# A graph network: the last tile of two groups in 32 by GpSimd gathers instead of ScalarE's single-row transfers

### What does this kernel compute?

```python
for l in range(3):
    h = emb                              # for l > 0 normalised over the nodes, times gamma, plus beta
    x_i, x_j = h[dst], h[src]
    hk = relu(concat([x_i, x_j], 1) @ linA_w[l].T + linA_b[l])
    w = sigmoid(hk @ linB_w[l].T + linB_b[l])
    prop = segment_sum(w * x_j, dst, 6250)
    emb = relu(concat([h, prop], 1) @ lin_w[l].T + lin_b[l])
return emb @ final_w.T + final_b
```

### What does the change do?

The two lanes of single rows go, with their buffer, semaphores and row-number loads; all groups gather four tiles into the eight common buffers, and the waits count whole groups throughout. The rest is as it was.

```diff
-ROWS = 8
-FAR = {19: 0}
-NEAR = {3: 1}
...
-        def slot(k0, off):
-
-            return Grows[:, off % U, :, :] if lane(k0, off) is None else lone[:, lane(k0, off), :, :]
...
-        mp = dict(ahead=True, rows=all_landed, window=window_landed, offsets=offsets_landed, **mp_sems)
+        mp = dict(ahead=True, rows=rows_landed, window=window_landed, offsets=offsets_landed, **mp_sems)
...
                 def layer_gather(k0, off):
-                    tiles = T if lane(k0, off) is None else T - 1
                     freed = (mp["agg"], km + k0 + (off - U + 1)) if reached(k0, off, U) else None
-                    gather(T1, slot(k0, off), tiles, off, kl + k0 + GR, freed)
+                    gather(T1, Grows[:, off % U, :, :], T, off, kl + k0 + GR, freed)
...
-                        act.wait_ge(*gathers_landed(stage, k0, off + LOOKAHEAD - U))
+                        act.wait_ge(*rows_landed(stage, k0, off + LOOKAHEAD - U))
...
-                def eight_rows(n, part):
-
-                    lo = ROWS * part
-                    act.load(act_regs, lone_ids[:, P * n + lo:P * n + lo + ROWS])
-                    for m, reg in enumerate(act_regs):
-                        node = act.snap(reg, min_val=0, max_val=N - 1)
-                        act.dma_start(lone[lo + m:lo + m + 1, n, T - 1, :],
-                                      T1[bass.ds(node, 1), :]).then_inc(rows_in[n][l // 2], 16)
...
-                def step(k0, off, stop=V, rows=True):
+                def step(k0, off, stop=V):
                     if reached(k0, off, U - LOOKAHEAD):
                         idx_ahead(l + 1, k0, off, stop)
                     if reached(k0, off, 1) and off - 1 < stop:
                         gate_of(k0, off - 1)
-                    if rows:
-                        lone_rows(k0, off)
...
-                    for landed in done["rows"](l + 1, k0, off):
-                        dve.wait_ge(*landed)
+                    dve.wait_ge(*done["rows"](l + 1, k0, off))
```

More of the change, by code:

```diff
@@ L110, in gnn_kernel @@
     BODIES = NG // V
-    LANES = len(FAR) + len(NEAR)
-    assert NG == BODIES * V + U and V == 2 * P // ROWS and (BODIES * V + max(NEAR) + 1) * GE <= E
+    assert NG == BODIES * V + U
     GR = -(-E // GE)
@@ L224, in gnn_kernel @@
         gate = sb("gate", [P, 4, T])
-        lone = acc[:, 1, 0:LANES * T * TW].rearrange("p (k t c) -> p k t c", k=LANES, t=T)
-        lone_ids = acc[0:1, 1, LANES * T * TW:LANES * (T * TW + P)].bitcast(I32)
         selP = PS[7][:, :].rearrange("p (b c) -> p b c", b=4)
@@ L332, in gnn_kernel @@
         gathered = [sem(f"gathered{n}") for n in range(U)]
-        rows_in = [[sem(f"rows_in{n}_{m}") for m in range(2)] for n in range(LANES)]
-        act_ids_in = sem("act_ids_in")
         win_in = [sem(f"win_in{n}") for n in range(4)]
@@ L357, in offsets_landed @@
             return offs_in[off // 4 % 2], 2 * k0 + (stage * 2 * NG + 16 * (off // U + 1))
[L359 to L363, removed]
-        def slot(k0, off):
-            return Grows[:, off % U, :, :] if lane(k0, off) is None else lone[:, lane(k0, off), :, :]
[L369 to L395, removed]
-        mp = dict(ahead=True, rows=all_landed, window=window_landed, offsets=offsets_landed, **mp_sems)
+        gat = dict(ahead=True, rows=rows_landed, window=window_landed, offsets=offsets_landed, **gat_sems)
+        mp = dict(ahead=True, rows=rows_landed, window=window_landed, offsets=offsets_landed, **mp_sems)
         x_total = sem("x_total")
@@ L408, in one_by_one @@
         def one_by_one(sems, w):
-            return dict(ahead=False, rows=lambda stage, k0, off: [(x_rows, w * 64 + 64)],
+            return dict(ahead=False, rows=lambda stage, k0, off: (x_rows, w * 64 + 64),
                                    window=lambda stage, k0, off: (x_win, w * 32 + 32),
@@ L944, in idx_ahead @@
                     if reached(k0, off, U - LOOKAHEAD):
-                        act.wait_ge(*gathers_landed(stage, k0, off + LOOKAHEAD - U))
+                        act.wait_ge(*rows_landed(stage, k0, off + LOOKAHEAD - U))
                     elif stage > 0 and off + LOOKAHEAD < REST:
-                        act.wait_ge(*gathers_landed(stage - 1, LAST, off + LOOKAHEAD))
+                        act.wait_ge(*rows_landed(stage - 1, LAST, off + LOOKAHEAD))
                     elif stage > 0:
-                        act.wait_ge(*gathers_landed(stage - 1, LAST - U, off + LOOKAHEAD) if stage == 1 else
-                                    gathers_landed(stage - 1, LAST - V, V - U + off + LOOKAHEAD))
+                        act.wait_ge(*rows_landed(stage - 1, LAST - U, off + LOOKAHEAD))
                     copy_idx(k0, off + LOOKAHEAD)
@@ L1005, in _ @@
             node_steps(act, NT // 2, ((0, ln_block), (7, ln_sqrt), (10, ln_to_x1), (10, ln_to_h)), BL)
-            act_regs = [act.alloc_register(f"act_row{n}") for n in range(ROWS)]
             for l in range(L):
@@ L1095, in _ @@
                 for off in range(REST + 1):
-                    step(LAST, off, REST, off == 0)
+                    step(LAST, off, REST)
                 with extra_windows(act, l + 1) as at:
@@ L1623, in mp_hidden @@
                                     PS[off % 2][:, :].rearrange("p (t c) -> p t c", t=T),
-                                    slot(k0, off)[:, :, D:2 * D], ALU.add).then_inc(done["hidden"], 1)
+                                    Grows[:, off % U, :, D:2 * D], ALU.add).then_inc(done["hidden"], 1)
                 def mp_logit(k0, off, done=mp):
@@ L1794, in gat_sjT @@
                     pe.wait_ge(done["mx"], k0 + (off - 1))
-                for landed in done["rows"](0, k0, off):
-                    pe.wait_ge(*landed)
+                pe.wait_ge(*done["rows"](0, k0, off))
                 for t in range(T):
@@ L1935, in mp_agg @@
                     for t in range(T):
-                        i = mm(PS[2 + off % 2][:, 0:W], slot(k0, off)[:, t, 0:D], selw[:, off % 4, W * t:W * t + W],
+                        i = mm(PS[2 + off % 2][:, 0:W], Grows[:, off % U, t, 0:D], selw[:, off % 4, W * t:W * t + W],
                                start=(t == 0), stop=(t == T - 1))
```

### What did one profiled run look like?

How to read it: one execution, slowest core, us unless ns; L and a number is a source line. 1 busy time by engine, 2 the same in 40 slices (tenths; PEclk the granted TensorE clock), 3 DMA queues, 4 the chain that set the end, 5 groups by cost and what they waited for, 6 DMA issues and landing times.

```text
span 11769.4 us, 161181 instructions
## 1 busy us (share of the span) xinstructions
PE 4617.8 (39%) x26703; PEld 4043.1 (34%) x26704; DVE 4873.8 (41%) x25807; ACT 1355.1 (12%) x5175; POOL 5888.4 (50%) x6246
## 2 busy tenths in 40 slices
PE   4555555555633333333343333333334333333333
PEld 3444444444532222222232222222223222222223
DVE  4555555555633333333343333333334333333334
ACT  2222222222310000000010000000001000000001
POOL 4444444444355555555545555555554555555554
PEclk5555555555555555555555555555555555555555
DMA  4222222222233333333333333333333333333333
GB/s 118 85 85 84 84 85 85 85 84 83 80 111 91 92 92 90 91 93 90 92 112 93 92 91 91 92 91 91 92 92 112 93 90 92 92 90 91 92 91 88
DMA packets 638368, 1078.97 MB, mean 92 GB/s; under 512 B 323785, under 2 KB 398441, under 8 KB 637197
## 3 DMA queue, kind: packets, MB, share of 16 engines
q0 software_dynamic: 296832, 810.95, 23.8%
q1 hardware_dynamic: 305500, 247.79, 7.0%
q10 hardware_dynamic: 35156, 12.72, 0.5%
HBM read 1025.41 MB, written 45.47 MB: 91 GB/s over the span
## 4 chain that ended last, share of the span: by engine, by line
ACTq 41%; issue 31%; another core or an unknown queue 11%; DVE 7%; PE 5%; ACT 4%; DVEq 1%; DMA 0%; POOL 0%; SPq 0%; POOLq 0%
ACTq L1049 27%; ACTq L1048 7%; ACTq L1046 4%; ACT gate L1040 3%; PE ps L1836 2%; DVE junk L1278 1%; PE ps L1825 1%; PE ps L1833 1%; ACT idx L902 1%; ACTq L1039 1%; ACTq L902 1%; DVEq L1240 0%; ACTq L1054 0%; DVE tt L1403 0%
## 5 line engine op out<-in xcount | busy, mean ns | idle before, releaser
L804 POOL DMA_INDIRECT G<-mp_rows,idx x4404 | 4163.7, 945 | 4067.1 <-ACT idx L902 2581.9
L1936 PE MATMUL ps<-selw,G 128*128 128x32 f32 x8808 | 2077.5, 400 | 4712.8 <-DVE selw L1642 3858.5
L1936 PEld LDWEIGHTS ps<-selw,G 128*128 128x128 f32 x8808 | 1960.5, 328 | 4973.9 <-issue 4699.6
L1642 DVE TENSOR_TENSOR selw<-ps,gate 128x128 f32<-128x128 f32 x1173 | 341.6, 291 | 4840.7 <-ACT gate L1040 4309.1
L804 POOL DMA_INDIRECT G<-gat_rows,idx x1564 | 1479.6, 946 | 1578.9 <-ACT idx L902 860.5
L902 ACT COPY idx<-idx_all 128x4 int32 (+1 forms) x1568 | 300.0, 192 | 7660.7 <-issue 7660.7
L1633 DVE SCALAR_TENSOR_TENSOR junk<-pen,ps 128x128 f32<-128x128 f32 x4692 | 1057.5, 278 | 0.1
L1622 DVE TENSOR_TENSOR pen<-ps,G 128x512 f32<-128x512 f32 x1101 | 751.5, 683 | 287.1 <-issue 286.3
L1926 PE MATMUL ps<-awin,ring 96*128 96x128 bf16 x4692 | 718.2, 308 | 273.0 <-issue 141.7
L1606 DVE TENSOR_TENSOR ring<-ring,ps 96x512 bf16<-96x512 bf16 x1173 | 793.8, 677 | 61.4 <-ACT acc L1036 61.4
L1825 PE MATMUL ps<-sel,ex 128*4 128x32 f32 x3128 | 230.3, 238 | 1431.5 <-DVE tt L1403 1431.5
(11 more groups left out here) (205 smaller groups left out, 5521.5 us busy)
## 6 DMA issues: line engine op xcount, KB each, us to landing
acc<-mp_rows ACTq DMA_DIRECT2D x9216, 1.0 KB
ring<-rel_dst SPq DMA_DIRECT2D x294, 384.0 KB
G<-mp_rows,idx POOLq DMA_INDIRECT x4404
ring<-rel_dst SPq DMA_DIRECT2D x98, 512.0 KB
awin<-mp_dst_rows SPq DMA_DIRECT2D x1173, 24.0 KB
G<-gat_rows,idx POOLq DMA_INDIRECT x1564
mp_rows<-acc SPq DMA_DIRECT2D x36, 512.0 KB, 3.0
mp_dst_rows<-acc SPq DMA_DIRECT2D x36, 384.0 KB
```

The costliest lines, as they stand in the source:

```text
L804: pool.indirect_dma_start(out=to[:, t, :], out_offset=None, in_=table, in_offset=bass.IndirectOffsetOnAxis(ap=idx[:, T * u + t:T * u + t + ...
L1936: i = mm(PS[2 + off % 2][:, 0:W], slot(k0, off)[:, t, 0:D], selw[:, off % 4, W * t:W * t + W], start=(t == 0), stop=(t == T - 1))
```

### How fast was the old version?

| | |
|---|---|
| measured, median of 3 | 11761.91 us (11759.5 to 11764.78) |
| profiled execution, time / span | 11771.23 / 11769.4 us |
| granted TensorE clock, mean | 0.509 |
| TensorE / VectorE busy | 4617.8 us (39%) / 4873.8 us (41%) |
| ScalarE / GpSimd busy | 1355.1 us (12%) / 5888.4 us (50%) |
| DMA, mean | 92 GB/s |
| chain that ended last | ScalarE's DMA queue 41%, issue 31% |
| of 50 us from 3350 us on (message layer 1) | TensorE 17.39, VectorE 19.80, ScalarE 3.15, GpSimd 26.09 us busy |

### What did the forecast say?

ScalarE was taken to bound the message layers at 7.05 us a group, then GpSimd at 5.00; 2.05 us a group saved makes 2360 us, 11762 - 2360 = 9400, plus a little for loop turns: 9420 us, range 9330 to 9600.

### Did it help?

New time over old: 0.8937, so faster.

The changed kernel takes 10505.94 us (median of 8 runs, 10501.13 to 10520.42), the kernel before 11757.9 us on the same chips; ratio 0.8937, interval 0.8927 to 0.8947. That is 1252 us less, about half of the 2360 us of the sum, and outside the predicted 9330 to 9600 us. All but the first of them are single executions, and the kernel before itself varied by 0.3% there, so differences of that size are not read.

What follows compares the result with a forecast made beforehand.

Steps and rivals of the forecast that it cites:

- the sum: Message layers: 7.05 - 5.00 = 2.05 us a group saved, over 384 groups in each of three layers, 2360 us.
- ScalarE sets the pace: Message layers: two ScalarE steps take 14.09 us, 7.05 us a group, mostly single-row transfers and the gaps ahead of them.
- GpSimd starts a gather every 1.25 us where it is not held back: GpSimd's gathers: 16 in 20.01 us at the layer's beginning, so four make 5.00 us a group.
- The danger that was named: Continuous gathers stretch from 1.25 to 1.76 us beside window loads and busier VectorE: about 11890 us; slower given 0.03.
- The index copy, four groups ahead: ScalarE's index copy runs some 20 us ahead, which should cover a gather's landing and the logit ahead of it.
- Next in line is GpSimd: After ScalarE, GpSimd sets 5.00 us a group; VectorE at 2.8 us and TensorE at 2.5 us lie below.

Runs made afterwards that it cites:

- the first of them: The kernel before with ScalarE's single-row transfers, their register loads and the waits for them left out: 10257.07 us, ratio 0.8829 to the kernel before.

### Why the prediction had the cause right and the size wrong

The main cause of the gain is the one forecast: ScalarE's 9216 single-row transfers, with their register loads, set the pace of the message layers at 7.05 us a group. With these alone left out of the old kernel it took 0.8829 of its time; with the whole change it takes 0.8937. The size was wrong: 9330 to 9600 us were forecast, 10505.94 measured.

- ScalarE sets the pace: right. After the change its index copy waits 1.7 us in 1400 us for its own issuing; before, 2444.7 of 2600.
- GpSimd starts a gather every 1.25 us where it is not held back: right for every run of gathers. The mean span of a gather is 946 ns after, 945 before. The danger that was named, gathers stretched beside a busier VectorE, did not come.
- The index copy, four groups ahead, comes early enough for GpSimd: right; GpSimd waits 1.8 us in 1400 us for it.
- Next in line is GpSimd, which at four gathers of 1.25 us sets the pace at 5.00 us a group, since VectorE with 2.8 and TensorE with 2.5 us of busy time lie below it: this step failed. The pace is 6.0 us, 18.00 us for three groups, because after 12 gathers, typically, GpSimd stops for 3.3 us, until TensorE's release of a buffer arrives. The gain in the sum, 7.05 - 5.00 = 2.05 us a group, should have been 1.05; times 1173 groups that is 1230 us, for 1252 measured.

What stands in place of the failed step: the compute engines are not busy in that time, their handoffs are late, that is, the semaphore updates by which TensorE and VectorE tell that they are done. In one stop an addition on VectorE started 8 us after the products that it needed had ended by their record, 2.5 us after the last gather of a run. With no gather about, the same chain takes 2.53 us a group. With two gathers of four left out, the kernel took 0.6445 of the old time; with GpSimd kept as busy by memsets instead, 0.8164, with no late update and hardly a stop; with all gathers at half the bytes, 0.8929, no change; with six buffers for eight, 0.8912, no change either. So the density of gathers makes the handoffs late, not GpSimd's busy time, the bytes or (from eight to six) the number of buffers.

The prediction read the pace of gathers at a layer's beginning, when TensorE and VectorE have no groups to hand over. That shows what GpSimd can issue, not what it does to the others. And the same stretch held the answer, for the engines still hand over the layer's preparation there. ScalarE's copies of TensorE's preparation products, 1.20 us apart at first, come 8 to 11 us apart once the gathers, begun at 6086.70, have run for some 10 us (timeline of ScalarE in the kernel before):

```profile
6095.74 0.58 ACT L1021 CAST acc<-ps 128x512 bf16<-128x512 f32 x1
...
6103.31 0.58 ACT L1021 CAST acc<-ps 128x512 bf16<-128x512 f32 x1 [6.29 <-remote]
...
6113.90 0.58 ACT L1021 CAST acc<-ps 128x512 bf16<-128x512 f32 x1 [9.48 <-remote]
...
6122.99 0.37 ACT L1021 CAST acc<-ps 128x256 bf16<-128x256 f32 x1 [7.99 <-remote]
```

All 13 updates of these products are recorded there: the first eight came within 0.1 us of the product's recorded end, the last three 10.5, 19.9 and 28.2 us after it, and ScalarE's copy started 0.02 us behind each of these three. In the groups too the kernel before had the hint: GpSimd made eight gathers and stopped for 4 to 5 us, and of the updates after TensorE's products and weighted sums 63% and 65% came over 1 us late. Whether ScalarE's long transfer steps of 7.19 us were themselves stretched by gathers was not tried.

The Trainium skill, "SBUF — State Buffer", section "Who interferes with whom", says that DMA never contends with a compute engine, and that TensorE waits for nobody there. The durations in the trace agree: the addition on VectorE takes 683 ns before and 687 after, the weighted-sum matmul 400 ns in both (though the trace models the ends of matmuls). What comes late is the release after an instruction, and of that the section says nothing.

Open: what in the chip holds these updates, whether a gather's issuing or the signals of its landing do it, and, for TensorE, whether it is the update or the end of the instruction itself that is late, since the ends of matmuls are modelled.

### What carries over to other kernels?

When one engine's issuing bounds a loop, the next bound is not the next largest busy time: look for the wait that stays when that engine is idle, and check whether a recorded end answers to its release. Where GpSimd gathers densely, price the handoffs of TensorE and VectorE in a stretch in which gathers and compute run together, and where a pace is read from one engine's rows, look at what the others wait for in the same microseconds. A control that keeps an engine equally busy with other work tells its time from its side effects.

### What did the runs show of the hardware?

Dense gathers and semaphores: with runs of gathers 1.25 us apart, 62% of the updates after TensorE's products and 81% of those after its weighted sums came over 1 us after the instruction's recorded end, the latest tenth over 8.5 and 5.8 us; with two gathers and two memsets in 5.13 us none did. The update after VectorE's addition was on time in both, and ScalarE's updates were in the changed kernel.

The gather's span on GpSimd ends before the data move: its last packet ended 1.48 us later (median). The Trainium skill, "Perfetto Trace Analysis", section "DMA Instruction — SWDGE (GPSIMD)", says the same, that the profiler's end is that of generating descriptors; the trace agrees. So the row of a gather tells its issuing alone.

Memsets by GpSimd ran at 1.82 us for 128x2048 fp32 beside VectorE's work, and no update was late in that run.
